# Causal mask by rectifier and triangle in place of products; broadcast of the thought without copies

## What was changed

The products with `below` go. ScalarE first writes the rectified negative of the differences (`floor_seg`, `Relu` of minus the bank), and then takes the exponential of its negative in place (`exp_floor`); above the diagonal this gives 1 instead of 0. VectorE multiplies the product of B and C by a triangle of ones, in PSUM (`mask`), ahead of each `weights`. The next `segments` waits for the rectifier instead of the exponential. The 128 copies of the thought go: TensorE takes one column of `th_half` with a step of zero as its stationary operand. `spread_bias` stands ahead of the last `down` of each thought. In the second FFN `turn_u(6)` goes ahead of `spread(1)` and `gate2(1)` behind it, and ScalarE has `evac_u(6)` ahead of `gate2(1)`. The scaling of `beta` comes ahead of that of `gamma`, and several semaphores are merged.

```diff
-            def exp_seg(p):
+            def floor_seg(p):
                 act.wait_ge(seg_ready, p + 1)
                 if p >= E_BUFFERS:
                     act.wait_ge(y_ps, p - E_BUFFERS + 1)
-                act.activation(E(p).rearrange("p h l -> p (h l)"), seg_ps[:, :], ACT.Exp).then_inc(E_done, 1)
+                act.activation(E(p).rearrange("p h l -> p (h l)"), seg_ps[:, :], ACT.Relu, scale=-1.0).then_inc(seg_floor, 1)
+
+            def exp_floor(p):
+                act.wait_ge(seg_floor, p + 1)
+                flat_E = E(p).rearrange("p h l -> p (h l)")
+                act.activation(flat_E, flat_E, ACT.Exp, scale=-1.0).then_inc(E_done, 1)
...
-            exp_seg(0)
+            floor_seg(0)
+            exp_floor(0)
...
             gelu(STEPS + 3)
             square(7)
+            evac_u(6)
             gate2(1)
-            evac_u(6)
...
             def spread_bias(f):
                 pe.wait_ge(ld_bc, all_of(2))
                 pe.wait_ge(bc_b_done, 3)
+                pe.wait_ge(hs_done, STEPS * (f + 1))
                 pe.matmul(bank[4], ones_r[:, :], bc_b_parts[:, :].unsqueeze(1).to_broadcast([P, NB, D]), start=True, stop=False)
...
-                        last = pe.matmul(bank[4][:, b * D:(b + 1) * D], th_rep[:, t, b, :], w_bc[:, t, :], start=False,
+                        last = pe.matmul(bank[4][:, b * D:(b + 1) * D], th_half[:, b, t:t + 1].to_broadcast([P, P]), w_bc[:, t, :], start=False,
                                          stop=(b == NB - 1 and t == KT - 1))
...
                 if s == 3:
                     turn(0, 1)
+                    spread_bias(0)
                 down(0, s)
...
                 if p >= 1:
-                    pe.wait_ge(E_done, p)
+                    pe.wait_ge(seg_floor, p)
...
                 for j in range(2):
-                    pe.matmul(bank[2 + j], seg_stat[:, i, :], seg_mov[:, g, 4 * j:4 * (j + 1), :], start=True, stop=False)
-                for j in range(2):
-                    last = pe.matmul(bank[2 + j], ident_b[:, :], below[:, :].unsqueeze(1).to_broadcast([P, 4, P]), start=False, stop=True)
+                    last = pe.matmul(bank[2 + j], seg_stat[:, i, :], seg_mov[:, g, 4 * j:4 * (j + 1), :], start=True, stop=True)
                 last.then_inc(seg_ready, 1)
...
-            spread_bias(0)
             turn(0, 2)
             spread(0)
...
             within_chunk(7)
+            spread_bias(1)
             down(1, 3)
+            turn_u(6)
+            spread(1)
             gate2(1)
-            spread_bias(1)
-            spread(1)
-            turn_u(6)
             turn_xn2(2)
...
-                    dve.tensor_scalar(th_rep[:, :, b, :], T[:, :, 0, b].unsqueeze(2).to_broadcast([P, KT, P]), mean[:, b:b + 1], 0.5,
+                    dve.tensor_scalar(th_half[:, b, :], T[:, :, 0, b], mean[:, b:b + 1], 0.5,
                                       ALU.add, ALU.mult).then_inc(rep_done, 1)
...
-                dve.tensor_scalar(below[:, :], tri[:, :], -1.0, 1e30, ALU.add, ALU.mult).then_inc(row_of, 1)
...
+            def mask(p):
+
+                dve.wait_ge(G_ps, p + 1)
+                dve.tensor_tensor(bank[1][:, 0:P], bank[1][:, 0:P], tri[:, :], ALU.mult).then_inc(masked_done, 1)
+
             def weights(p):
                 dve.wait_ge(E_done, p + 1)
-                dve.wait_ge(G_ps, p + 1)
+                dve.wait_ge(masked_done, p + 1)
...
+            mask(0)
             weights(0)
```

More of the change, by code:

```diff
@@ L71, in macaron_program @@
         xnT2 = sb("xnT2", [P, 2, KT, P])
-        th_rep = sb("th_rep", [P, KT, NB, P])
         yo = sb("yo", [P, 2, DI])
@@ L77, in macaron_program @@
         E_more = sb("E_more", [P, 4, NH, P])
-        beyond_w_in = sb("beyond_w_in", [P, 2 * KT * NI - NT * P - 4 * NH * P])
+        beyond_w_in = sb("beyond_w_in", [P, 2 * KT * NI - NT * P - 4 * NH * P + KT * NB * P])
         ident = sb("ident", [P, P])
@@ L82, in macaron_program @@
         tri = sb("tri", [P, P])
-        below = sb("below", [P, P], BF16)
         quarter = sb("quarter", [P, 9])
@@ L166, in macaron_program @@
         mu = sb("mu", [P, 2, NB])
+        th_half = sb("th_half", [P, NB, KT])
         m2 = sb("m2", [P, NB])
@@ L258, in macaron_program @@
         ld_d = [sem(n) for n in ("ld_d1_first", "ld_d1_second", "ld_d2_first", "ld_d2_second")]
-        consts_zeroed, consts_done, gamma_ready, beta_ready, out_scaled = map(
-            sem, "consts_zeroed consts_done gamma_ready beta_ready out_scaled".split())
+        consts_zeroed, consts_done, affine_ready, out_scaled = map(
+            sem, "consts_zeroed consts_done affine_ready out_scaled".split())
         rows_T, cols_ready = map(sem, "rows_T cols_ready".split())
@@ L268, in macaron_program @@
         w_hi, w_left, w_mid, w_lo = map(sem, "w_hi w_left w_mid w_lo".split())
-        centre_done, d2b_done, warm_done = map(sem, "centre_done d2b_done warm_done".split())
+        centre_done, d2b_done = map(sem, "centre_done d2b_done".split())
         xl_ps, xl_done, beta_in_done, xg_done = map(sem, "xl_ps xl_done beta_in_done xg_done".split())
@@ L272, in macaron_program @@
             sem, "last_ps agg_ps c0_done th0_done mean0_ps mu_done".split())
-        th_done, sq_done, sq_left, sq_lo, t_left, t_lo, mean_ps, moments_done, m2_done, vs_done, rs_done, gWm_done, hc_done = map(
-            sem, "th_done sq_done sq_left sq_lo t_left t_lo mean_ps moments_done m2_done vs_done rs_done gWm_done hc_done".split())
+        th_done, sq_done, sq_left, sq_lo, t_left, mean_ps, moments_done, m2_done, vs_done, rs_done, gWm_done, hc_done = map(
+            sem, "th_done sq_done sq_left sq_lo t_left mean_ps moments_done m2_done vs_done rs_done gWm_done hc_done".split())
         c1_ps, gW_done, c1_done, h_ps, hs_done, hb_done, gelu_done, h_left, h_lo = map(
@@ L282, in macaron_program @@
             sem, "proj_ps tap0_done conv_done xc_done z_ps sz_done".split())
-        ones_r_done, gate_b_done, rows_zeroed = map(sem, "ones_r_done gate_b_done rows_zeroed".split())
+        ones_r_done, gate_b_done = map(sem, "ones_r_done gate_b_done".split())
         row_of, csT_ps, cs_hi_done, cs_rows_done, mov_done, stat_done = map(
             sem, "row_of csT_ps cs_hi_done cs_rows_done mov_done stat_done".split())
-        seg_ready, E_done, M_done, G_ps, Bt_ps, Bt_done = map(
-            sem, "seg_ready E_done M_done G_ps Bt_ps Bt_done".split())
+        seg_ready, seg_floor, E_done, M_done, G_ps, masked_done, Bt_ps, Bt_done = map(
+            sem, "seg_ready seg_floor E_done M_done G_ps masked_done Bt_ps Bt_done".split())
         xt_ps, xt_done, xdt_done, xw_done, xD_done, st_ps, Sd_done, S_done = map(
@@ L380, in _ @@
                 pool.memset(t[:, :], v).then_inc(consts_zeroed, 1)
-            pool.memset(gate_b_parts[:, :].bitcast(F32), 0.0).then_inc(rows_zeroed, 1)
-            pool.memset(bc_b_parts[:, :].bitcast(F32), 0.0).then_inc(rows_zeroed, 1)
-            pool.memset(T[:, :, 3, :], 1.0).then_inc(rows_zeroed, 1)
+            pool.memset(gate_b_parts[:, :].bitcast(F32), 0.0).then_inc(consts_zeroed, 1)
+            pool.memset(bc_b_parts[:, :].bitcast(F32), 0.0).then_inc(consts_zeroed, 1)
+            pool.memset(T[:, :, 3, :], 1.0).then_inc(consts_zeroed, 1)
             pool.wait_ge(consts_zeroed, 6)
@@ L405, in add_beta @@
             def add_beta(x, part):
-                pool.wait_ge(beta_ready, 1)
+                pool.wait_ge(affine_ready, 1)
                 pool.tensor_tensor(x[:, part, :], x[:, part, :],
@@ L430, in seg_moving @@
             def seg_moving(g):
-                pool.wait_ge(row_of, 8)
+                pool.wait_ge(row_of, 7)
                 pool.wait_ge(cs_rows_done, 5)
@@ L483, in tile_beta @@
                 pool.wait_ge(xn2_done, p + 1)
+                if ORDER[p] in LAST:
+                    pool.wait_ge(xnn_done, LAST.index(ORDER[p]) + 1)
                 add_beta(x_sb[2], slice(ORDER[p], ORDER[p] + 1))
@@ L620, in halve_affine @@
                 act.wait_ge(ld_aff, all_of(2))
-                act.activation(gam[:, :], gam[:, :], ACT.Copy, scale=0.5).then_inc(gamma_ready, 1)
-                act.activation(bet[:, :], bet[:, :], ACT.Copy, scale=0.5).then_inc(beta_ready, 1)
+                act.activation(bet[:, :], bet[:, :], ACT.Copy, scale=0.5).then_inc(affine_ready, 1)
+                act.activation(gam[:, :], gam[:, :], ACT.Copy, scale=0.5).then_inc(affine_ready, 1)
             act.wait_ge(consts_zeroed, 6)
-            act.activation(warm[:, :], mhalf[:, :], ACT.Gelu).then_inc(warm_done, 1)
+            act.activation(warm[:, :], mhalf[:, :], ACT.Gelu)
             act.activation(ones_r[:, :], ones[:, :], ACT.Copy).then_inc(ones_r_done, 1)
@@ L795, in _ @@
             evac_x(2)
-            exp_seg(0)
+            floor_seg(0)
+            exp_floor(0)
             evac_x(3)
             evac_x(4)
-            exp_seg(1)
+            floor_seg(1)
+            exp_floor(1)
             evac_x(5)
-            exp_seg(2)
```

(56 more changed lines are left out.)

## The program it belongs to

```python
x = x + 0.5 * ffn(layernorm(x))
x = x + mamba2(layernorm(x))          # 8 heads of 64, state 128
x = x + 0.5 * ffn(layernorm(x))

# ffn(x):
t = layer_norm(x)[:, -1, :] @ agg_w + agg_b            # one vector per batch
for _ in range(4):
    t = t + gelu(layer_norm(t) @ d1_w + d1_b) @ d2_w + d2_b
broadcast = (t @ bc_w + bc_b)[:, None, :]
out = layer_norm(x + sigmoid(x @ gate_w + gate_b) * broadcast)

# mamba2, the part within a chunk:
cs   = cumsum(dt * A)
Lmat = exp(where(i >= j, cs[i] - cs[j], -inf))          # causal decay, per head
Y    = einsum(C, B, Lmat, x * dt)                       # + the part carried by the state
```

## Baseline

| | before |
| --- | --- |
| time, median of 3 runs | 196.7 us (196.44 to 197.17) |
| the profiled execution: time, span | 197.04 us, 195.0 us |
| PE busy | 164.3 us (84%) |
| DVE busy | 163.5 us (84%) |
| ACT busy | 90.9 us (47%) |
| POOL busy | 84.8 us (44%) |
| 115 to 120 us: PE, DVE, ACT, POOL busy of 5.00 | 5.00, 4.12, 2.10, 4.84 |
| 145 to 150 us: PE, DVE busy of 5.00 | 4.76, 4.78 |
| 180 to 195 us: PE, DVE busy of 15.00 | 4.79, 12.39 |

### One profiled run, no edit

The page is one execution under the profiler, slowest core; times in us unless marked ns, Lnnn a source line. Parts: engine busy times, 40 slices in busy tenths (PEclk is TensorE's granted clock), DMA queues, the critical chain, the costliest instruction groups (busy, mean ns, idle before and its releaser), DMA issues. The chain is left out here.

```text
span 195.0 us, 4338 instructions
## 1 busy us (share of the span) xinstructions
PE 164.3 (84%) x1570; PEld 132.2 (68%) x1570; DVE 163.5 (84%) x495; ACT 90.9 (47%) x158; POOL 84.8 (44%) x109
## 2 busy tenths in 40 slices
PE   2797657899888998999697999999999999999710
PEld 2797546788546876877453468795878899978610
DVE  1789888898989999899998796867799888747995
ACT  3654364523354586899967543622253212314310
POOL 4103032555372400000389999653644263445580
PEclk9999999999999999999999999999999999999985
DMA  4997700000000000000000000000000000000013
GB/s 141 365 252 231 264 4 3 3 0 2 0 0 3 2 0 0 0 0 0 5 0 2 0 0 3 0 0 0 3 2 3 3 3 2 3 2 27 27 54 108
DMA packets 6768, 7.40 MB, mean 38 GB/s; under 512 B 1590, under 2 KB 6236, under 8 KB 6748
## 3 DMA queue, kind: packets, MB, share of 16 engines
q1 hardware_dynamic: 6452, 6.08, 9.6%
q10 hardware_dynamic: 296, 1.05, 1.6%
HBM read 6.08 MB, written 1.05 MB: 37 GB/s over the span
## 5 line engine op out<-in xcount | busy, mean ns | idle before, releaser
L393 POOL TENSOR_TENSOR rstd<-ve,mhalf 128x2 f32<-128x2 f32 (+1 forms) x24 | 16.8, 700 | 23.0 <-DVE ve L1383 18.0
L1768 DVE SCALAR_TENSOR_TENSOR cv<-seg_ps,conv_w,cv 128x511 f32<-128x511 f32 (+2 forms) x24 | 17.7, 746 | 0.6
L393 POOL TENSOR_TENSOR rs<-vs,mhalf 128x2 f32<-128x2 f32 x9 | 7.3, 811 | 24.0 <-DVE vs L1499 20.1
L1196 PE MATMUL bank<-w_out,cv 128*128 128x256 f32 x64 | 15.5, 386 | 0.5 <-ACT cv L717 0.5
L434 POOL TENSOR_TENSOR seg_mov<-cs_rows,head_of_row 128x1024 fp32r<-128x1024 f32 x2 | 3.8, 1898 | 27.4 <-DVE cs_rows L1792 27.4
L1007 PE MATMUL bank<-Hh,w_d 128*128 128x24 bf16 x384 | 11.3, 177 | 5.0 <-DVE Hh L1535 5.0
L1007 PEld LDWEIGHTS bank<-Hh,w_d 128*128 128x128 bf16 x384 | 10.5, 100 | 6.7 <-DVE Hh L1535 6.6
L980 PE MATMUL bank<-T,w_d 128*128 128x24 bf16 (+1 forms) x384 | 11.4, 178 | 2.0 <-DVE T L1483 2.0
L1085 PE MATMUL seg_ps<-xnT,w_in 128*128 128x512 f32 x48 | 12.7, 404 | 0.4 <-DVE cv L1768 0.4
L1196 PEld LDWEIGHTS bank<-w_out,cv 128*128 128x128 f32 x64 | 11.5, 190 | 2.2 <-ACT cv L717 1.0
L1098 PE MATMUL bank<-w_in,xnT 128*128 128x512 f32 x48 | 12.6, 401 | 0.0
(11 more groups left out here) (243 smaller groups left out, 483.7 us busy)
## 6 DMA issues: line engine op xcount, KB each, us to landing
E_Sd<-in_L_attn_in_proj_kernel SPq DMA_DIRECT2D x1, 1288.0 KB, 9.6
xc<-in_L_ffn_d_w ACTq DMA_DIRECT2D x2, 512.0 KB, 3.9
xc<-in_L_ffn_d_w SPq DMA_DIRECT2D x2, 512.0 KB, 5.1
x<-in_L_attn_u SPq DMA_DIRECT2D x2, 512.0 KB, 7.0
result<-x SPq DMA_DIRECT2D x8, 128.0 KB, 1.7
w_out<-n_L_attn_out_proj_kernel SPq DMA_DIRECT2D x1, 512.0 KB, 11.3
w_agg<-in_L_ffn_agg_w SPq DMA_DIRECT2D x1, 256.0 KB, 4.8
w_gate<-in_L_ffn_gate_w SPq DMA_DIRECT2D x1, 256.0 KB
```

Of the source, the lines that this page charges most:

```text
L393: return pool.tensor_tensor(dst, src, mhalf[:, 0:1].to_broadcast([P, n]), ALU.pow)
L1196: last = pe.matmul(bank[7][:, 0:D], uT[:, p % 2, t, :], w_out[:, t, :], start=(t == 0), stop=(t == XT - 1))
L1768: dve.scalar_tensor_tensor(out=dst, in0=bank[(2, 3, 4)[n % 3]][:, 0:L - k], scalar=conv_w[:, ct, CW - 1 - k:CW - k], in1=dst, op0=ALU.mult ...
```

## Expected

TensorE and VectorE were taken to bound the scan in turn, both nearly full later in the second thought. Terms -0.2 - 0.5 + 0.4 - 0.3 - 0.3 = -0.9 us gave 195.8 us, range 193.9 to 197.7 us.

## Timing with the edit

The changed kernel took 202.4 us (median of four executions, 199.5 to 204.1) against 196.8 us before (four executions, 196.4 to 197.2). The profiled execution took 202.87 us, with a span of 201.1 us, 6.1 us more than before.

A forecast was written before the change was run, and what follows sets the result against it.

The forecast's parts named there:

- TensorE's eight pairs of mask products: Scan and second thought: removal takes 0.61 us a pair, 4.9 us in all, off TensorE; its remaining saving in the scan becomes waiting.
- ScalarE's second pass: Each chunk: an added pass of 1.02 us, mostly off the path since ScalarE sat idle 1.90 us before one.
- strongest way to the other side: Early scan: table load behind the rectifier and second passes delay x's evacuations about 2 us; 198.0 us; slower by over 0.5%: 0.19.
- Eight masks: VectorE: about 2.2 us; two fill 0.56 of a 0.76 us wait, winning some 0.2; three in the thought cost about 0.4.
- Two pairs less: Start of the second thought: two pairs of mask products fewer on TensorE gain another 0.5 us.
- The first spread: First spread of the thought: the change there gains another 0.3 us.
- The second spread: Where VectorE waited 1.93 us for the broadcast: copies and bias product leave the gap, so it lands about 0.3 us earlier.
- the end stays: End of the kernel: VectorE's own work, expected to stay as it was.

## Afterwards

### Why the prediction was wrong

The prediction was 195.8 us, 0.9 us faster; the kernel took 202.4 us, 5.7 us slower by the medians of all executions (199.5 to 204.1 against 196.4 to 197.2 us). The main cause is TensorE's clock: once the 16 mask products are gone, the granted clock falls to 0.50 (1.2 instead of 2.4 GHz) for 10 us in the middle of the second thought, behind a stretch in which TensorE had less to do, and the time from the sixth to the eighth weights grows from 13.84 to 17.46 us. With products of no use put back in their places the clock stayed at 0.976 to 0.984 in every execution, that stretch took 14.25 us and the kernel 200.0 us (199.55 to 200.89), with 5 us more work for TensorE. These are four executions against four, and the fastest of both are alike. What makes it firm is the clock of all executions: below 0.975 in 16 of the 24 of kernels without such products, and in none of 70 of kernels with them.

The rest, about 2 us, is there at an equal clock too: the changed kernel's fastest execution had a span of 197.7 us at a mean clock of 0.977, the kernel before 195.5 to 195.7 us at 0.977 or 0.978. It is ScalarE's order and VectorE's masks, partly offset by the spread.

Point by point:

- *TensorE's eight pairs of mask products, 4.9 us, are taken off, and what is not on the path becomes waiting.* The size was right and the waiting came, but waiting was taken as free. This is the step that failed most. Between 137 and 139 us TensorE was busy 1.06 of 2.00 us, in the step where a pair of mask products used to stand; with a pair of no use there it was busy 1.65 us. From 141.7 us on its clock was half. The stretch to the eighth weights lost 3.6 us, of which 3.2 us came back with the products of no use.
- *ScalarE's second pass mostly stays off the path.* This failed too, and what the prediction named as its strongest way to the other side happened: the table load of 1.28 us came behind the rectifier, TensorE waited 2.15 us for an evacuation, and the first weights came 2.09 us late. With the load moved into ScalarE's wait 1.16 us of it came back. The prediction's sum for this course was 198.0 us, with no term for the clock; the four executions took 199.5 to 204.1 us.
- *Eight masks cost about 2.2 us of VectorE's time; two fill 0.56 us of a wait of 0.76 us in the middle of the scan, three in the thought cost 0.4 us.* The duration was right, 0.29 us each. The other three masks had no term. From the first to the fourth weights the kernel lost 1.04 us. Leaving the masks out of an otherwise equal kernel, one with all the mends below, took 1.13 us off that stretch, 2.46 us off the whole scan in the two profiled executions, and 1.1 us off the median (197.45 to 196.34 us). The masks also move VectorE's products with two inputs in SBUF behind GpSimd's, and each one that comes second there took 1.2 to 1.6 instead of 0.7 to 0.9 us. In the thought the size was about right: two of the three masks stand between the sixth and the eighth weights, and with the clock held up that stretch was 0.41 us longer.
- *Two pairs less at the start of the second thought are worth 0.5 us.* This was not seen: from the fourth to the sixth weights the changed kernel took 17.83 us, and with products of no use in place of the pairs 17.82 us.
- *The first spread brings 0.3 us.* Behind it the kernel was 1.47 us ahead, as the eight products of the spread took 2.21 instead of 3.14 us in sum and began 0.54 us earlier. With the mask as before and only the spread's part changed the kernel took 196.25 against 197.35 us, a gain of 1.1 us by the medians (ratio 0.996, 0.993 to 0.999).
- *The second spread brings 0.3 us, and the end stays.* 0.27 us and 0.20 us earlier.

With three mends together, products of no use, the table load in the wait and the exponentials behind the evacuations, the kernel took 197.45 us against 197.33 us before: then the masks and what stays of ScalarE's delay take up just the gain of the spread.

The Trainium skill ("TensorE: Matmul & The Clock Gate", Part 1) says that the default state of the engine is throttled and that activity releases it, and that the moment of the change varies from run to run. The traces agree in part: the long fall came behind a stretch of less activity in all three profiled kernels that had it, and the changed kernel's mean clock ranged from 0.946 to 0.977 in four executions. But less activity alone was not enough, as the next paragraph shows.

What stays open is what decides in one execution whether the clock falls. Ahead of the long fall TensorE was busy 1.06 of 2.00 us in the changed kernel and with the table load moved, and 1.49 and 1.57 us in two windows with the exponentials moved; the kernels without that fall had 1.65 us or more in the windows at this place. Yet between 95 and 97 us TensorE was busy only 0.76 us in the kernel before and 0.55 us with the exponentials moved, and the clock stayed at 1.00. Near 97 us it fell in the changed kernel, with the spread's part alone and with all mends together, and in none of the four other kernels with the same spread, though in the one without masks TensorE was as busy (1.39 and 0.91 us of the two windows of 2.00 us ahead, against 1.37 and 0.90 us with all mends). Open is also why the first spread's products were so long before. Whether a mask made by ScalarE or GpSimd alone would keep the spread's gain wasn't tried.

### What to carry to other kernels

Before taking products off TensorE where it is not the last to end, look at how densely it works in the stretches around them: products that look superfluous can be what keeps its clock up, and the price is paid later, in work that was not changed. Putting useless products back in the same places is a cheap experiment that tells the clock from the dependencies. Read the clock of every execution, and not only the profiled one: here the fastest executions with and without these products took the same time. When an activation is split in two functions, see where the table load lands, and when an operation is added to an engine that shares work in time with another one, price the shift of its neighbours as well as its own duration.

### What the runs showed of the hardware

- The granted clock went to half at 141.7 us though TensorE had no long pause: in the kernel after, it was busy 1.06 us between 137 and 139 us and all of the 2 us before and behind, and its longest wait there was 0.76 us.
- A low stretch is not sure to come: one program, the changed kernel with the table load moved into a wait, ran with a mean clock of 0.989 in 197.6 us and of 0.956 in 202.5 us.
- Two products in SBUF, on VectorE and GpSimd, exclude each other: started 0.03 us behind, VectorE's took 1.57 us, and started 0.14 us ahead, 0.68 us, with GpSimd's at 1.04 and 1.44 us. The Trainium skill ("SBUF — State Buffer", SBUF: two separate sides) calls the shared port pair "an exclusive lock"; the trace agrees: GpSimd's product ended at 117.72 us, and VectorE's, 0.68 us long by itself, 0.56 us behind it at 118.28 us.
- A stationary fp32 operand that is one column taken with a step of zero loads in the time of a full one: 190 ns in the median, as with the 128 copies.
